# Moving the bf16 split of row maxima and the additions to x from VectorE to GpSimd, with a new interleaving of four sequences

### What is the reference?

```python
h = mha(q, k, v) @ self_o_w + self_o_b
x = x + h * gate_msa                              # gated update
...
scores = jnp.einsum('bqhd,bkhd->bhqk', q, k) / jnp.sqrt(jnp.float32(D))
top_s, top_i = jax.lax.top_k(scores, TOPK)        # TOPK = 16
attn = jax.nn.softmax(top_s, axis=-1)
vg = jnp.take_along_axis(v_bh[:, :, None, :, :], top_i[..., None], axis=3)
o = jnp.einsum('bhqk,bhqkd->bqhd', attn, vg).reshape(B, L, C)
...
x = x + h * g_mca                                 # gated update
h = _ln(x) * (1 + sc_mlp) + sh_mlp
x = x + _swiglu(h, w_m1, b_m1, w_m2, b_m2) * g_mlp
```

### What was edited?

The two instructions of `max_parts`, and the addition of `upd` to `x` after five of the eight updates, are issued by GpSimd and no longer by VectorE. In the top-16 attention the turned scores of a pair come two pairs behind its top-16 (three before). The order strings of all engines and the tile assignments are new; only the beginning of VectorE's is shown, and the whole of GpSimd's old one.

```diff
-                if j >= 3:
-                    steps.append(("top_T", j - 3))
-                if j in (5, 7):
-                    steps.append(("values", a, (j - 5) // 2))
-            steps += [("top_T", HP - 3), ("top_T", HP - 2), ("values", a, 2), ("top_T", HP - 1), ("values", a, 3)]
+                if j >= 2:
+                    steps.append(("top_T", j - 2))
+                if j in (4, 6):
+                    steps.append(("values", a, (j - 4) // 2))
+            steps += [("top_T", HP - 2), ("values", a, 2), ("top_T", HP - 1), ("values", a, 3)]
...
-POOL_STEPS = {"stats", "ones_rows", "rest"}
+POOL_STEPS = {"stats", "project", "mlp2", "mlp3", "max_parts", "ones_rows", "rest"}
...
     "dve":
-        "00121233002200220111100202202020022330332111110000101330103000332222231112222021301030111112220200000000033322"
...
-        "12112111221133323333313333313131333133113333333",
+        "01012323011331331333131131330030012222211213333233332002220201131103313111000222233332233331221110030303300012"
...
+        "3003001313131322000031113123030202233111131102202222120102010111222200002012010100000220010021112202000220020",
     "pool":
-        "012320100232113302012300122300012000100232023221202211131121113333313333",
...
@@ vector engine, update()
-                    dve.wait_ge(*single_taken(key))
-                    nc.vector.tensor_tensor(x[s][:, :, :], upd[s][:, :, :], x[s][:, :, :], ALU.add).then_inc(S["x_updated"][s], 1)
...
@@ vector engine: max_parts removed; GpSimd: added
+            def max_parts(s, a, g):
+                if a == A_3C:
+                    b, n = tops[s, "top", 2 * g + 1]
+                    pool.wait_ge(top_step[b], 4 * n + 3)
+                else:
+                    pool.wait_ge(*pair_taken((s, "windows", g) if a == A_3W else (s, "scores", a, GROUP[a] * (g + 1) - 1)))
+                both = max_split(s, a, g)
+                nc.gpsimd.tensor_copy(both[:, :, :, 0, :], maxima_of(s, a, g)).then_inc(S["max_step"][s], 1)
+                pool.wait_ge(S["max_step"][s], max_parts_done(a, g) - 1)
+                nc.gpsimd.tensor_tensor(both[:, :, :, 1, :], maxima_of(s, a, g), both[:, :, :, 0, :], ALU.subtract).then_inc(S["max_step"][s], 1)
+
+            def add_update(s, key):
+                pool.wait_ge(*single_taken(key))
+                nc.gpsimd.tensor_tensor(x[s][:, :, :], upd[s][:, :, :], x[s][:, :, :], ALU.add).then_inc(S["x_updated"][s], 1)
...
```

More of the change, by code:

```diff
@@ L150 @@
 DVE_STEPS = {"stats", "apply", "products", "l0_scores", "l0_normalise", "l0_router", "l0_router_norm", "l0_hidden", "l0_experts",
-             "l0_out", "scores", "max_parts", "windows", "top", "rest", "out_natural", "project", "mlp2", "swiglu", "swiglu_up", "mlp3"}
-POOL_STEPS = {"stats", "ones_rows", "rest"}
+             "l0_out", "scores", "windows", "top", "rest", "out_natural", "project", "mlp2", "swiglu", "swiglu_up", "mlp3"}
+POOL_STEPS = {"stats", "project", "mlp2", "mlp3", "max_parts", "ones_rows", "rest"}
 SP_STEPS = {"qkv", "split1", "split2", "stack_read", "maxT", "store"}
@@ L157 @@
     "pe":
[L158 to L162, removed]
@@ L163 @@
-        "223112323233231112323111113311113213312211331112111333133333113331333113333133333333333",
+        "01010313332131313333113313130113232332232121233103031233313123010333323323203332032310132311230321111021303031"
+        "31113201110102220101331332121233333122333132233313332133210310213221300322222300003231231131202111120123332312"
+        "21113313331111133133133312313310330103220300132031002123130012223022220222130112103221311322110302020021121131"
+        "11211133200023022113000103131031200300300032000210023122232020222032033102221222322132121120200330312320113332"
@@ L164 @@
+        "13100031310002133100223231000120330000002100133101220330302132320112302320223130302112012020321111011220000220"
+        "020201110220211221200000111110102212202020101000000000022002221212002100012000202020020",
     "act":
-        "00121202001022020220022002323131010011002112322321133301130100310000330001200002222120220302202022323112113312"
-        "21021212110000100000000210102222122032001001223332223132330123330010233023222300100000013101313110133112101102"
-        "12222220122203000223332313233131323012331300230002232203333100000211111113121211121221021333321200022233333030"
@@ L168 @@
-        "33103111103000012331110211230321303300122220101113222223232323312311133111321332111111113333133313133333333333",
+        "01013313321313133331131310132332322321221001213120130333332230333033203223210230331313110110101010112113333122"
+        "33333331331231221231222222303233321202212211311111113313133313331333003000130012130013010022222232023231232203"
+        "02000211111112111232322110313313000030000001003210322032233022212222212111200030322313131310121332223100200300"
+        "00001001331012330321322023022313002120202021111000200201102211220000011111122202010000000220222121002000002200",
@@ L169 @@
     "dve":
-        "00121233002200220111100202202020022330332111110000101330103000332222231112222021301030111112220200000000033322"
-        "22232222021300011313333000002000020221131131311113102220202022222001033333333131312220200022231113131300001111"
-        "21233333232000001331213123202000000101001023023030213122101222323232121210212000222003232033111112311131321113"
-        "12112111221133323333313333313131333133113333333",
+        "01012323011331331333131131330030012222211213333233332002220201131103313111000222233332233331221110030303300012"
@@ L174 @@
+        "11122021111333333332111221323332222333011110010111222323000000010121313232322222000011133232323231331033020202"
+        "3003001313131322000031113123030202233111131102202222120102010111222200002012010100000220010021112202000220020",
     "pool":
-        "012320100232113302012300122300012000100232023221202211131121113333313333",
+        "01231333021133322131010233221303120013331123233101122330013322200113332313313220330013133220113130022111310202"
+        "22121020111222000201010000220001220020",
@@ L176 @@
     "sp":
-        "00002222010111221000033133202220223000103101102222113333220300031101102223233130002103203202220111101212333321"
-        "1113203113133312333313",
+        "33331131132221233133000023321111033331022123231211123313300010232232002323331110100303110322202131121210200220"
+        "2130021200010200020120",
 }
@@ L181 @@
     "pair":
-        "00201011001201102021201010210210210212012020110010120220121201021012012021001212012120121201210202012002101010"
-        "21202102102012002120210201201021021021212010212102112010210120202101102202010120120002121120120120102102020110"
-        "2102110120110212010210200212012221120102222010211201021102012210222101221021110220122201020112221",
+        "00202111202021010201210201021221020210012002012010210210210210210200220120212012012120101201210212102102101201"
+        "21012010220120102120121200211002102012122102012220120101202101201021112012210210012010121022002102121210210112"
+        "0102102012020102102021200121120210001011101210200020012012111012212001221200200020101220102000212",
     "single":
-        "00101001010010100000010110101101011101001010100110010101010001001001110100000100110010000011010101010010000000"
-        "10100110010110001101110111001001010110110101101110110111101011010010011000010011001110111001111010010000001000"
-        "010101000110101101100001101110100110000000110000001111000000",
+        "01011011010101011011010101011010101101011010110110010101100110100001011100111011001011011001010011110100011100"
+        "10010011010100010100010101101011010001010011101010010110110111110100110110100111010101101101010111010000110100"
+        "100110011110010110000111101111101110011111111110000010010001",
     "probs":
-        "07670670706706707067076570570570605605675045045704670767076076070760760767067067676706706507675046756306063473"
-        "06703073063676376363736373",
+        "07607607076070676705675675750750507057067547574750750570705705707057057057570570575705705757045457647647647474"
+        "74574647047676746064565656",
     "mask":
-        "03203201230132133123123131231231",
+        "03020203303230101032302321313113",
     "s1":
-        "01101010100101100110100101010110",
+        "01011110011010101010101010101010",
 }
@@ L1240, in maxima @@
                     .then_inc(pair_done(key), 1)
[L1243 to L1252, removed]
             def normalise(s, a):
@@ L1347, in _ @@
                 l0_router=l0_router_max, l0_router_norm=l0_router_norm, l0_hidden=l0_silu, l0_experts=l0_route,
-                l0_out=l0_update, scores=maxima, max_parts=max_parts, windows=window_maxima, top=top_16, rest=rest_16,
+                l0_out=l0_update, scores=maxima, windows=window_maxima, top=top_16, rest=rest_16,
                 out_natural=normalise, project=project_out, mlp2=mlp2_out, swiglu=swiglu, swiglu_up=swiglu_up, mlp3=mlp3_out))
@@ L1355, in inverse_root, with project_added, mlp2_added, mlp3_added @@
```

(11 more changed lines are left out.)

### What does the profiler show before the change?

How to read it: one execution, slowest core, us unless ns; L and a number is a source line. 1 busy time by engine, 2 the same in 40 slices (tenths; PEclk the granted TensorE clock), 3 DMA queues, 4 the chain that set the end, 5 groups by cost and what they waited for, 6 DMA issues and landing times.

```text
span 671.1 us, 12707 instructions
## 1 busy us (share of the span) xinstructions
PE 497.2 (74%) x4785; PEld 293.3 (44%) x4785; DVE 469.7 (70%) x1512; ACT 289.0 (43%) x510; POOL 66.3 (10%) x81
## 2 busy tenths in 40 slices
PE   0789898879869788888886768855987727724957
PEld 0568575534424343454553335323645414412535
DVE  2375728494656477655365979899798999999821
ACT  0133343546655756776644526524533314212320
POOL 0110301010000000000000011111211111112100
PEclk9989999896977989999897758767788967776676
DMA  9140053401720524404437102230133001200000
GB/s 339 39 159 1 0 113 77 95 2 52 171 65 2 126 50 110 96 3 96 96 98 167 26 1 60 60 73 2 39 81 82 3 1 53 44 9 1 1 9 8
DMA packets 42105, 42.13 MB, mean 63 GB/s; under 512 B 3747, under 2 KB 38970, under 8 KB 39614
## 3 DMA queue, kind: packets, MB, share of 16 engines
q1 hardware_dynamic: 41326, 36.66, 23.4%
q10 hardware_dynamic: 720, 4.66, 1.7%
HBM read 24.68 MB, written 16.26 MB: 61 GB/s over the span
## 4 chain that ended last, share of the span: by engine, by line
DVE 43%; PE 34%; DMA 9%; issue 6%; ACT 4%; SPq 3%; POOL 1%; POOLq 0%; DVEq 0%; ACTq 0%
DVE s L1285 7%; DVE m L1278 6%; DVE rowmax L1238 6%; DVE s L1303 6%; DVE m L1298 5%; PE single L798 4%; PE single L569 4%; PE pair L669 3%; DMA arena<-parts_scratch 3%; DMA parts_scratch<-arena 2%; PE pair L737 2%; PE pair L751 2%; PE pair L881 2%; DMA row_vectors<-in_rows 2%; PE pair L681 2%
## 5 line engine op out<-in xcount | busy, mean ns | idle before, releaser
L1015 ACT ACTIVATE PT<-pair 128x1024 f32<-128x1024 f32 x136 | 136.3, 1023 | 49.6 <-PE pair L853 26.8
L1238 DVE TENSOR_REDUCE rowmax<-pair 128x4 f32<-128x1024 f32 x96 | 112.4, 1218 | 49.0 <-PE pair L737 48.9
L798 PE MATMUL single<-PT,V 128*9 128x256 f32 x1024 | 78.5, 431 | 9.5 <-ACT PT L1015 7.0
L559 PE MATMUL single<-ident,natural 128*128 128x128 f32 x112 | 26.3, 322 | 44.6 <-DVE natural L1107 36.9
L1367 POOL TENSOR_SCALAR mask<-s 128x1024 bf16<-128x1024 f32 x32 | 33.5, 1048 | 207.5 <-DVE s L1303 182.7
L1355 POOL TENSOR_TENSOR rstd<-ve,minus_half 128x2 f32<-128x2 f32 x36 | 25.1, 697 | 292.2 <-DVE ve L1097 291.9
L1278 DVE MAX8 m<-pair 128x8 f32<-128x256 f32 x128 | 45.3, 415 | 9.1 <-PE pair L833 8.9
L1285 DVE MATCH_REPLACE8 s<-m,pair 128x256 f32<-128x256 f32 x128 | 51.5, 413 | 0.0
L1303 DVE MATCH_REPLACE8 s<-m,s 128x256 f32<-128x256 f32 x128 | 50.9, 408 | 0.0
L737 PE MATMUL pair<-arena 48*128 48x256 bf16 x384 | 38.1, 308 | 14.6 <-DMA arena<-parts_scratch 7.4
L1031 ACT COPY arena<-single 128x256 f32<-128x256 f32 x64 | 23.8, 372 | 57.5 <-PE single L798 57.1
(11 more groups left out here) (164 smaller groups left out, 850.1 us busy)
## 6 DMA issues: line engine op xcount, KB each, us to landing
arena<-parts_scratch SPq DMA_DIRECT2D x40, 384.0 KB, 5.5
parts_scratch<-arena SPq DMA_DIRECT2D x40, 192.0 KB, 2.4
parts_scratch<-arena SPq DMA_DIRECT2D x40, 128.0 KB, 2.2
parts_scratch<-arena SPq DMA_DIRECT2D x40, 64.0 KB, 1.7
weights<-in_mats ACTq DMA_DIRECT2D x1, 1664.0 KB, 7.5
weights<-in_mats ACTq DMA_DIRECT2D x1, 1412.5 KB, 10.6
weights<-in_mats SPq DMA_DIRECT2D x1, 1280.0 KB, 5.9
gates<-gates_scratch SPq DMA_DIRECT2D x4, 320.0 KB, 7.2
```

Source lines behind the costliest of these rows:

```text
L559: mm = pe.transpose(single(key)[:, t * 128:(t + 1) * 128], src[:, t, :], ident[:, :])
L798: mm = pe.matmul(single(out_key)[VQ * c:VQ * c + VC, 0:T], V[s][:, k * H + h, :], PT[e][:, c % 2, k, :], start=(k == 0), stop=(k == NT - 1 ...
L1015: nc.scalar.activation(PT[e][:, :, :, :].rearrange("p a b t -> p a (b t)"), pair(key)[:, :, :], ACT.Exp, scale=SCALE).then_inc(pair_done(k ...
L1238: nc.vector.tensor_reduce(maxima_of(s, a, j // n)[:, :, :, j % n].rearrange("q t p -> q p t"), pair(key)[:, :, :].rearrange("q p (t k) -> ...
```

### What were the times without the change?

| what | value |
|---|---|
| time, median of two runs | 682.75 us (677.24 to 688.27) |
| the profiled execution | 672.93 us, span 671.1 us |
| TensorE (PE) busy | 497.2 us, 74% |
| VectorE (DVE) busy | 469.7 us, 70% |
| ScalarE (ACT) busy | 289.0 us, 43% |
| GpSimd (POOL) busy | 66.3 us, 10% |
| mean granted TensorE clock | 0.842 |
| chain that ended last, by engine | DVE 43%, PE 34%, DMA 9%, issue 6%, ACT 4% |

### What happened to the run time?

The kernel now needs 2.9% less time.

The changed kernel takes 657.92 us (median of 11 runs, 649.76 to 667.36), the kernel before, run beside it, 682.18 us (10 runs, 669.03 to 694.93). The ratio is 0.971, with a 95% interval from 0.964 to 0.979: 2.9% faster. The profiled execution of the changed kernel took 656.09 us, with a span of 654.3 us and a mean granted TensorE clock of 0.836.

The account below looks back on a forecast made before the run. TensorE was taken to bound the kernel early, VectorE from 400 to 640 us in the top-16 stage. The terms 12.9 + 2 + 8 - 3 - 2, about 18 us, took 682.75 us to 665 us, range 642 to 686.

Parts of the forecast that it names:

- The new order: Before 400 us: new interleaving and scores turned two pairs behind fill idle VectorE time with top-16 work; 8 us gained.
- The splits: From 400 to 640 us: bf16 subtractions (4.1 us) and copies (3.3 us) leave saturated VectorE, paid in full.
- 2 us for all that was removed before it: Before 400 us: removals from VectorE only shorten waits of an engine with slack; 2 us gained.
- The additions: From 400 to 640 us: additions to x leave saturated VectorE, their time paid in full; 5.5 us gained.
- VectorE held up by more GpSimd work: From 400 to 640 us: VectorE is held up while GpSimd works, so more GpSimd work takes back some 3 us.
- The longer way through GpSimd: Maxima to turned maxima: about 1 us longer per group, mostly hidden, but not at the last sequences' end; 2 us lost.
- the rival behind it: Moved pieces queue behind GpSimd's mask and root work, stalling TensorE 0.5 us at 48 groups: 24 us, 707 us; slower: 0.13.

### Why was the prediction right, and which of its terms were not?

The forecast was 665 us and faster. Measured were 657.92 us, 2.9% less by the ratio, some 20 us (24.3 us between the two medians), where 17.8 us had been forecast. The sum came out near, but part of that is luck: one of its terms was wrong in place, one gain and two losses that it counted do not show.

**The main cause is the new order and the moved splits, on top of each other, in parts of about the same size.** With the new order alone, splits and additions left on VectorE, the kernel took 671.3 us beside 679.7 (8.5 us, ratio 0.988, interval 0.980 to 0.995). With the splits alone moved, under the old order and well placed in GpSimd's queue, it took 670.5 us beside 678.7 (8.2 us, ratio 0.991, interval 0.985 to 0.997). The product of the two ratios is 0.978; both together without the additions measured 0.972 (661.9 us beside 680.9), the whole change 0.971. What the product leaves over lies inside the intervals.

**The new order: 8 us counted, 8.5 us measured.** The size was a guess that held. The order was thought to fill idle VectorE time ahead of the top-16 stage, the stretch in which VectorE takes the 16 highest scores of each row and is saturated. The trace of the order alone shows that much: in the first 400 us VectorE was busy 249.7 us and not 238.8, the stage starts 14.6 us earlier, and TensorE's waits for the split maxima are 21.6 us in sum, where they were 34.7. But the stage ends only 0.7 us earlier in that trace, at a lower granted clock (0.69 against 0.77 between 400 and 640 us), so how the early start becomes 8.5 us is not shown. How much of it is the two pairs behind was not tried, since the order strings are laid out for it.

**The splits: 7.4 us counted in the saturated stage, and 2 us for all that was removed before it.** Under the old order this was right in mechanism and size: with the splits alone moved and first in GpSimd's queue, the time from the first to the last top-16 maximum fell from 254.4 to 247.5 us. Under the new order the sum was near and the place wrong. With the additions on VectorE, moving the splits took the ratio from 0.988 to 0.972, about 10 us; in the traces the stage became only 4.2 us shorter and started 6.6 us earlier. With the additions on GpSimd it became 2.2 us shorter and started 12.7 us earlier. So in these single executions VectorE's time was paid ahead of the stage too, where the prediction saw slack, and in the whole change the stage even lasts 5.0 us longer than before.

**The additions: 5.5 us counted, no gain shown.** With the additions back on VectorE the kernel took 661.9 us, ratio 0.972 against 0.971 for the whole change. Two other pairs of kernels that differ in the additions give 0.984 with them moved against 0.988, and 1.005 against 1.002. The first two pairs are not sharp enough to exclude 5.5 us (0.8%), the third, under the old order, speaks against it, and the three lie on both sides of nothing. The prediction counted all the additions' busy time in the saturated stage and no wait for them, though the addition is followed by the layer norm's statistics, which VectorE makes. Once GpSimd adds, VectorE waits for it, 5.9 us in the changed kernel and nothing before. That is not the whole answer: only 1.7 us of these waits fall between 400 and 640 us, and the stage did become 4.7 us shorter with the additions moved (264.1 to 259.4 us). The time behind it became 4.5 us longer (40.1 to 44.6 us), at a granted clock of 0.82 and not 0.91. Whether the move itself brings that about, or the clock of these two executions, is open. An addition takes 726 ns on GpSimd. The Trainium skill, "GPSIMD Engine Reference", section 4.1, puts elementwise work with two inputs about 2 times slower on GpSimd than on VectorE; here it is 1.7 times against the 424 ns that VectorE takes with no mask beside it, and 1.5 times against VectorE's mean of 485 ns.

**VectorE held up by more GpSimd work: 3 us counted as a loss.** The mechanism is there, the loss is not. A normalisation takes 342 ns alone. One that started while GpSimd's mask ran took 1059 to 1070 ns, one that started while GpSimd's addition ran 734 ns, and both ended 0.08 us behind GpSimd's instruction. But four started during a mask in the kernel before; in the changed one it was one, and two during an addition. So the mean between 400 and 640 us fell from 500 to 423 ns, although GpSimd was busy 35.5 us more over the span. In these traces it counts which instructions meet, and not how long GpSimd is busy; that they met less often had not been foreseen.

**The longer way through GpSimd: 2 us counted, and the rival behind it.** No loss shows: TensorE's waits for the split maxima are 17.1 us in the changed kernel, and 21.6 us under the same order with the splits on VectorE. The rival was that the splits queue on GpSimd behind roots and masks and TensorE then stalls, 0.5 us at each of 48 groups, 24 us in sum. It does not decide the changed kernel, but it is real. With the old order and GpSimd's steps simply in the order in which VectorE triggers them, moving the splits gained nothing (684.8 us beside 680.9, ratio 1.002); with 12 of 48 splits put ahead in GpSimd's queue, it took 670.5 us beside 678.7 (0.991). So the queue cost about 1.1%, some 7 us, at few groups and dearly at each. A root of 0.69 us ahead of a split made TensorE wait 1.71 us where it had waited 0.78, and behind that wait the granted clock of TensorE fell, so that the next 16 matmuls of the same kind took 1.90 us and not 1.05. With the split ahead of the root the wait was 0.17 us and the matmuls took 1.05 us. The Trainium skill, "TensorE: Matmul & The Clock Gate", section "HAM oscillation — how this bites in real kernels", tells of a loop whose matmuls start at the low rate behind each wait for DMA. Here the low rate came behind a wait for GpSimd, which is shorter than the waits of that example; the trace shows the effect, and no run here shows that the same rule makes it.

What stays open: why the whole measured 0.971 and the two parts together 0.978 (the intervals allow that it is chance), and whether VectorE's time alone is the price of the splits under the new order. A kernel in which VectorE made every split a second time, into a buffer that nobody reads, took 666.4 us in the median, but its interval (ratio 0.969 to 1.009) is too wide to settle it.

### What carries over to other kernels?

Busy time taken from a saturated engine is not yet time won: follow what it does to the start of the saturated stage, to its length and to what lies behind it, and try each moved part by itself. Here the splits paid, under one order in the stage and under the other mostly ahead of it, while the additions, whose result VectorE itself reads next, brought waits and no gain that shows. When small steps move to an idle engine that works in order, place them in its queue by when their operands are ready and who waits for them; here 12 places in GpSimd's queue were worth about 1.1%, as much as the whole gain of the move under that order. To see such a loss, lay two traces with the same TensorE order beside each other and look for the first place where the distance between them grows.

### What did the runs show of the hardware that was not expected?

A wait of TensorE can cost about twice its length: 0.93 us more of waiting (1.71 against 0.78 us) stretched the piece of work around it from 5.90 to 7.99 us, because the granted clock stood at its lower level for a part of what followed (0.83 in the mean of 10 us, 1.00 before). VectorE's normalisation was held to the end of some GpSimd instructions that were running when it started: it takes 342 ns alone, 1059 to 1070 ns when a mask of 1.07 us was running and 734 ns when an addition of 0.72 us was, while a root of 0.7 us did not hold it (339 to 342 ns). And GpSimd's small instructions were hardly slower than VectorE's: a split's bf16 copy of 8 or 16 columns took 212 ns in the mean (173 on VectorE), the subtraction 216 ns (192), while its root of two columns took 709 ns.
